# A three-stage language-model tower: where the attention step spreads its denominators and rounds its output, and how the token table starts

**Profiler page.** How to read it: one execution, slowest core, us unless ns; L and a number is a source line. 1 busy time by engine, 2 the same in 40 slices (tenths; PEclk the granted TensorE clock), 3 DMA queues, 4 the chain that set the end, 5 groups by cost and what they waited for, 6 DMA issues and landing times. The chain is left out here.

```text
span 823.7 us, 13045 instructions
## 1 busy us (share of the span) xinstructions
PE 730.2 (89%) x4192; PEld 393.9 (48%) x4217; DVE 521.7 (63%) x843; ACT 353.9 (43%) x509; POOL 189.9 (23%) x153
## 2 busy tenths in 40 slices
PE   5999999359998998998877987589999999999997
PEld 2444444235665665665544433334454445444443
DVE  1777688487777677676644677696526552655661
ACT  4676676224233224223233455465315661477320
POOL 2000000461121112112100766344302440044000
PEclk9999999587999999999888999699999999999999
DMA  7577973430000000000000111000010000000011
GB/s 235 163 216 258 246 233 119 148 103 2 1 1 0 0 0 0 0 0 0 1 1 25 52 51 51 26 0 0 1 39 13 0 0 26 26 0 0 1 51 51
DMA packets 25708, 44.07 MB, mean 54 GB/s; under 512 B 5168, under 2 KB 6992, under 8 KB 25680
## 3 DMA queue, kind: packets, MB, share of 16 engines
q1 hardware_dynamic: 24400, 39.52, 15.1%
q0 software_dynamic: 1280, 4.20, 1.6%
HBM read 31.12 MB, written 12.58 MB: 53 GB/s over the span
## 5 line engine op out<-in xcount | busy, mean ns | idle before, releaser
L429 PE MATMUL p_row<-h,act_t 128*128 128x512 f32 x256 | 116.3, 603 | 3.9 <-ACT act_t L286 3.9
L1115 POOL TENSOR_TENSOR wqkv_raw<-wqkv_raw 128x512 f32<-128x512 f32 x56 | 82.5, 1473 | 84.1 <-ACT wqkv_raw L1175 83.3
L1401 PE MATMUL ps_gate<-x_hi,w_gu_t 128*128 128x512 f16 x256 | 98.4, 384 | 3.5 <-ACT wqkv_raw L1170 2.0
L1401 PE MATMUL ps_gate<-x_lo,w_gu_t 128*128 128x512 f16 x256 | 98.4, 384 | 0.0
L1401 PE MATMUL ps_up<-x_hi,w_gu_t 128*128 128x512 f16 x256 | 97.5, 381 | 0.0
L1401 PE MATMUL ps_up<-x_lo,w_gu_t 128*128 128x512 f16 x256 | 97.4, 380 | 0.0
L1263 DVE TENSOR_TENSOR hid<-ps_up,wqkv_raw 128x512 f32 (+1 forms) x64 | 44.2, 691 | 76.0 <-PE ps_up L1401 38.0
L429 PEld LDWEIGHTS p_row<-h,act_t 128*128 128x128 f32 x256 | 47.5, 193 | 57.5 <-issue 52.1
L578 POOL TENSOR_TENSOR r_cos<-qk,rope 128x640 f32<-128x640 f32 x16 | 24.9, 1558 | 192.2 <-DVE qk L707 192.2
L624 ACT COPY scale<-ps_den 128x512 f32<-128x512 f32 x16 | 9.4, 586 | 131.8 <-PE ps_den L936 131.8
L1175 ACT ACTIVATE wqkv_raw<-hid 128x512 f32 (+1 forms) x64 | 40.3, 630 | 59.6 <-DVE hid L1263 58.4
(11 more groups left out here) (183 smaller groups left out, 1420.0 us busy)
## 6 DMA issues: line engine op xcount, KB each, us to landing
h<-in_L_tok_W_dram SPq DMA_DIRECT2D x8, 1024.0 KB, 8.4
h<-in_L_ffn_w_gate_up_dram SPq DMA_DIRECT2D x16, 512.0 KB, 6.2
token_table<-h SPq DMA_DIRECT2D x32, 256.0 KB, 3.8
qp_raw<-in_L_ffn_w_proj_dram SPq DMA_DIRECT2D x8, 512.0 KB, 3.5
out_dram<-wo_raw SPq DMA_DIRECT2D x16, 256.0 KB, 2.0
b_bc<-in_L_tok_b_dram SPq DMA_DIRECT2D x8, 256.0 KB, 6.2
wqkv_raw<-in_L_attn_Wq_dram SPq DMA_DIRECT2D x1, 1024.0 KB, 7.7
wo_raw<-in_L_attn_Wo_dram SPq DMA_DIRECT2D x4, 256.0 KB, 6.7
```

What stands on the lines that cost most here:

```text
L429: last = nc.tensor.matmul(p_row[:, j % 2], act_t[:, c % 2, m, j * P:(j + 1) * P], w2[:, c % 2, m], start=(m == 0), stop=(m == KD - 1))
L1115: nc.gpsimd.tensor_tensor(acc, acc, sq[:, b], ALU.add).then_inc(acc_done, 1)
L1401: last = nc.tensor.matmul(bank[:, b], w_gu_t[:, k, bass.ds(col, P)], x[:, m % 2, k], start=(k == 0 and x is x2_hi), stop=(k == KD - 1 and ...
```

**Starting point.**

| what | value |
|---|---|
| median of three executions | 830.36 us |
| the profiled execution's own time | 825.5 us |
| its span | 823.7 us |
| TensorE busy | 730.2 us (89%) |
| VectorE busy | 521.7 us (63%) |
| ScalarE busy | 353.9 us (43%) |
| GpSimd busy | 189.9 us (23%) |
| mean granted TensorE clock | 0.956 |

**Computes.**

```python
# token stage: 8 codebooks of 512 entries, 16 -> 512 -> 512
embeds = embed_table[ids]; cb = ids // 512
for k in range(8):
    h = gelu(embeds @ W1[k] + b1[k], exact) @ W2[k] + b2[k]
    out = out + where(cb == k, h, 0)
# attention, 16 query heads and 4 key/value heads of 32, causal over 128 tokens
h = h + attention(layernorm(h))     # rope on q and k, rounded to bfloat16; softmax, times 512**-0.5; @ Wo + bo
# feed-forward, weights quantised to three values in groups of 64
h = h + ((rms_norm(silu(x @ Wg.T) * (x @ Wu.T))) @ Wp.T)    # x = layernorm(h), 512 -> 2048 -> 512
```

**Change tried.** In attention, the product that spreads the inverted denominators is issued by TensorE in the middle of the query product instead of behind it, and both output products come before the transposes of the rotated queries and keys. VectorE inverts the denominators before it splits the maxima, multiplies and splits the output before it rotates, with the copy of the queries between the two; ScalarE rounds the output before it copies the maxima.

In the table phase, the first W2 block comes in four loads with a semaphore each, the first row product waits for one gelu and one load at a time, the order of the next loads is another, a gelu of one element is put at the head of ScalarE's work, and TensorE runs small products of the identity before the first transposes and behind the first hidden product.

```diff
@@ -124,6 +124,7 @@
         sb = lambda name, shape, dt=F32: ctx.enter_context(nc.sbuf_tensor(name, shape, dt))
         sem = lambda name: ctx.enter_context(nc.semaphore(name))
         ps = lambda name, shape, dt=F32: ctx.enter_context(nc.psum_tensor(name, shape, dt))
+        warm_s = sb("warm_s", [P, 1])
         emb_nat = sb("emb_nat", [P, CB, RB, E])
         emb_rep = sb("emb_rep", [P, 2, RB, P // E, E])
         w1_t = sb("w1_t", [P, CB, P])
@@ -154,7 +155,9 @@
         emb_in, w1_in, b1_in, ids_in = sem("emb_in"), sem("w1_in"), sem("b1_in"), sem("ids_in")
         emb_tr, emb_done = sem("emb_tr"), sem("emb_done")
         b1_tr, b1_ready = sem("b1_tr"), sem("b1_ready")
-        w2_in = [sem(f"w2_in{i}") for i in range(2)]
+        w2_first = [sem(f"w2_first{m}") for m in range(KD)]
+        w2_in = [sem(f"w2_in{c}") for c in range(CB)]
+        warm = sem("warm")
         b2_in = [sem(f"b2_in{i}") for i in range(2)]
         hid_done, gelu_done = sem("hid_done"), sem("gelu_done")
         row_mm, row_done = sem("row_mm"), sem("row_done")
@@ -181,7 +184,7 @@
         def _(sp):
             def load_w2(c):
                 wait(sp, row_mm, RB * (c - 1))
-                sp.dma_start(w2[:, c % 2], w2_rows[:, c]).then_inc(w2_in[c % 2], 16)
+                sp.dma_start(w2[:, c % 2], w2_rows[:, c]).then_inc(w2_in[c], 16)
 
             def load_b2(c):
                 wait(sp, row_done, RB * (c - 1))
@@ -217,11 +220,12 @@
                          emb.rearrange("(c p j) e -> p c (j e)", p=P, j=RB)).then_inc(emb_in, 16)
             for m in range(KD):
                 sp.dma_start(w1_t[ROWG * m:ROWG * m + E], W1[:, :, m * P:(m + 1) * P].rearrange("c e h -> e c h")).then_inc(w1_in, 16)
-            load_w2(0)
+            for m in range(KD):
+                sp.dma_start(w2[:, 0, m], w2_rows[:, 0, m]).then_inc(w2_first[m], 16)
+            load_b2(0)
             load_gate_up(0)
-            load_b2(0)
+            load_w2(1)
             load_gate_up(1)
-            load_w2(1)
             load_b2(1)
             for s in range(NT):
                 c = s // 2
@@ -247,6 +251,7 @@
 
         @block.gpsimd
         def _(pool):
+            nc.gpsimd.memset(warm_s[:], 0.0).then_inc(warm, 1)
             nc.gpsimd.memset(ident[:], 0.0).then_inc(ident_step, 1)
             pool.wait_ge(ident_step, 1)
             nc.gpsimd.affine_select(out=ident[:], in_=ident[:], compare_op=ALU.not_equal, fill=1.0, base=0,
@@ -312,6 +317,8 @@
                 act.wait_ge(wo_in, 16 * NG)
                 nc.scalar.copy(wo_hi[:, 2 * i:2 * i + 2], wo_raw[:, 2 * i:2 * i + 2]).then_inc(wo_hi_done, 1)
 
+            act.wait_ge(warm, 1)
+            nc.scalar.activation(warm_s[:], warm_s[:], ACT.Gelu)
             store_embedding(0)
             act.wait_ge(b1_ready, 1)
             for m in range(KD):
@@ -419,13 +426,16 @@
                 last.then_inc(hid_done, 1)
 
             def row(c, j):
-                if j == 0:
+                if j == 0 and c > 0:
                     pe.wait_ge(gelu_done, KD * (c + 1))
-                    pe.wait_ge(w2_in[c % 2], 16 * (c // 2 + 1))
-                    if c == 0:
-                        pe.wait_ge(b1_ready, 1)
+                    pe.wait_ge(w2_in[c], 16)
+                elif j == 0:
+                    pe.wait_ge(b1_ready, 1)
                 wait(pe, row_done, c * RB + j - 1)
                 for m in range(KD):
+                    if j == 0 and c == 0:
+                        pe.wait_ge(w2_first[m], 16)
+                        pe.wait_ge(gelu_done, m + 1)
                     last = nc.tensor.matmul(p_row[:, j % 2], act_t[:, c % 2, m, j * P:(j + 1) * P], w2[:, c % 2, m],
                                             start=(m == 0), stop=(m == KD - 1))
                 last.then_inc(row_mm, 1)
@@ -438,9 +448,16 @@
                     last = nc.tensor.transpose(p_q[:, n], q_out[:, u % 2, s * D + k * P:s * D + (k + 1) * P], identb[:])
                 last.then_inc(q_tr, 1)
 
+            def keep_busy(count):
+                with pe.Fori(0, count):
+                    for n in range(2):
+                        nc.tensor.matmul(p_row[:, 1, n * P:(n + 1) * P], ident[:], ident[:], start=True, stop=True)
+
+            keep_busy(3)
             transpose_embedding(0)
             pe.wait_ge(w1_in, 16 * KD)
             hidden(0)
+            keep_busy(2)
             for s in range(NT):
                 c, j = s // 2, 2 * (s % 2)
                 row(c, j)
@@ -633,10 +650,9 @@
                     deviations(4, NB, 4)
                 if not is_first(n):
                     store_scale(n - 1)
-                store_nmt(n)
-                if not is_first(n):
                     for half in range(2):
                         round_output(n - 1, half)
+                store_nmt(n)
                 for half in range(2):
                     exps(n, half)
                 if has_second(n):
@@ -768,13 +784,13 @@
 
             def step(n, b):
                 maxima(n)
+                if not is_first(n):
+                    invert(n - 1)
                 split_max(n)
                 if isinstance(n, int) and n < 2:
                     statistics(4 + 8 * n, 8 + 8 * n)
                     if n == 1:
                         add_epsilon(4, NB)
-                if not is_first(n):
-                    invert(n - 1)
                 if not is_last(n):
                     store_kv(n + 1, 1 - b)
                 if isinstance(n, int) and n == 1:
@@ -786,17 +802,16 @@
                 if second:
                     dve.wait_ge(h_done, n - 1)
                     nc.vector.bn_stats(h_stats[:, n - 2], h[:, n - 2]).then_inc(h_st, 1)
+                if not is_first(n):
+                    for half in range(2):
+                        output(n - 1, half)
                 if not is_last(n):
                     store_q(n + 1)
                 if not is_first(n):
                     for half in range(2):
-                        output(n - 1, half)
+                        split_output(n - 1, half)
                 if not is_last(n):
                     rotate_sin(n + 1)
-                if not is_first(n):
-                    for half in range(2):
-                        split_output(n - 1, half)
-                if not is_last(n):
                     rotate(n + 1)
                 if is_first(n):
                     statistics(8, 12)
@@ -856,8 +871,10 @@
                     last = nc.tensor.transpose(ps_x1[:, k * T:(k + 1) * T], xn[:, k * P:(k + 1) * P], ident[:])
                 last.then_inc(xt_mm, 1)
 
-            def product(out, c0, c1, done):
+            def product(out, c0, c1, done, midway=None):
                 for k in range(KD):
+                    if k == KD // 2 and midway is not None:
+                        midway()
                     for i, (x, w) in enumerate(((x_hi, wqkv_hi), (x_lo, wqkv_hi), (x_hi, wqkv_lo))):
                         last = nc.tensor.matmul(out, x[:, k], w[:, k, c0:c1], start=(k == 0 and i == 0),
                                                 stop=(k == KD - 1 and i == 2))
@@ -867,9 +884,9 @@
                 pe.wait_ge(xlo_done, n + 1)
                 product(ps_x1[:, 0:2 * KV], D, NQKV, kv_mm)
 
-            def project_q(n):
+            def project_q(n, midway=None):
                 wait(pe, qkt_out, n)
-                product(ps_x2[:], 0, D, q_mm)
+                product(ps_x2[:], 0, D, q_mm, midway)
 
             def transpose_qk(n):
                 pe.wait_ge(rot_done, n + 1)
@@ -952,8 +969,8 @@
                     values(n - 1, 1 - b)
                 if not is_last(n):
                     project_kv(n + 1)
-                    project_q(n + 1)
-                if not is_first(n):
+                    project_q(n + 1, None if is_first(n) else lambda: spread_inverse(n - 1))
+                else:
                     spread_inverse(n - 1)
                 transpose_max(n)
                 scores_t(n)
@@ -961,10 +978,9 @@
                     transpose_x(n + 2)
                 if not is_first(n):
                     output(n - 1, 0)
+                    output(n - 1, 1)
                 if not is_last(n):
                     transpose_qk(n + 1)
-                if not is_first(n):
-                    output(n - 1, 1)
 
             transpose_x(0)
             project_kv(0)
```

**After the run.** The edit saved 3.2% of the run time.

After the change the kernel takes 801.13 us (median of four executions, 800.59 to 802.21), the kernel before beside it 828.33 us (824.51 to 831.96). The ratio is 0.9684, with a 95% interval of 0.9641 to 0.9727: 27 us less. The profiled execution of after took 800.59 us, with a span of 798.8 us.

What follows compares the result with a forecast made beforehand. The prediction took TensorE's order of work, not its rate, to bound attention. From 830.4 us it took 23 us for attention and 3 us for the start, giving 804 us, between 797 and 813.

Steps and rivals of the forecast that it cites:

- The bound and the path: Attention: TensorE's order of work bounds; an earlier spread and low part remove its wait, 25.3 us over 15 steps.
- TensorE's order, and not its rate, bounds a step: Attention: TensorE stands still once per steady step, before the output product, until VectorE writes the low part; 1.61 us shown.
- I count 1.55 us in each of 15 steps: 23 us: Attention steps: the wait for the low part goes, saving 1.55 us in each of 15, 23 us in all.
- the rotation's sum would end in time: Attention step: the sum ends near 344.3, output products keep TensorE busy until about 345.0, so the transposes don't wait.
- the other side: Attention: the rotation comes after TensorE each step and more than refills the 25.3 us, about 840 us; slower given 0.02.
- about 3 us go: Table phase start: of 3.88 us idle before the first row product about 3 us go, and reach the end.
- the warming products cost under 1 us: Table phase: the few warming matmuls added on TensorE cost under 1 us.

**Why the prediction was right.**

The main cause of the measured 27 us is attention. The output of a block goes into its product as a rounded high part and a low part, the remainder. VectorE now writes the low part ahead of the rotation of the next queries and keys, from a scale (the inverted softmax denominators) that is spread early, so TensorE no longer stands still for it: that wait went from 25.3 us in 15 steps to 2.1 us in one. The attention changes alone took 22.9 us off the kernel, the table changes alone 4.7 us, and together they measured 27.2 us. The forecast was 804 us, with 23 us from attention and 3 us from the start; 801.13 us was measured. The bound and the path were named rightly. That attention's 23 us were met so closely is in part luck: the shorter steady step was worth only 13.5 us, and a gain that the forecast hadn't counted, at TensorE's clock, gave 6.7 us more in the trace. In what follows a step runs from one maximum search of VectorE to the next, and a steady step is one from the middle of attention at the full clock.

**TensorE's order, and not its rate, bounds a step: right.** The wait of 1.61 us in front of the output matmul went, as forecast, and the steady step fell from 15.59 to 14.69 us.

**"I count 1.55 us in each of 15 steps: 23 us": too much.** A steady step gave 0.90 us, or 13.5 us in 15 steps. The step of the argument that failed is that the rotation's sum would end in time for the transposes of the rotated queries and keys not to wait. They wait 0.71 us. The forecast had carried the durations of VectorE's operations over from the old order, and at the new places some are longer. The copy of the queries now comes just ahead of the low part, and GpSimd's cosine product starts when that copy ends, so it runs beside the low part. The second half of the low part took up to 1.78 us, where no half took over 0.43 us before. The sine product runs beside GpSimd's bias addition, as it did before. With GpSimd's two operations cut to 32 columns, and VectorE's work untouched, the low part's pair fell from 2.11 to 0.81 us, the sine product's from 1.99 to 0.94 us, the wait went, and the step was 13.73 us: even less than the forecast's 15.59 - 1.55 = 14.04 us.

The Trainium skill has this in "SBUF — State Buffer", section "Who interferes with whom": a VectorE instruction with two inputs in SBUF contends with a GpSimd instruction that reads SBUF, and the order of issue decides which of them is blocked. The trace agrees: the low part and the sine product have two inputs in SBUF and are stretched beside GpSimd's operations, while the multiplication by the scale, with one input in PSUM, took 0.76 us beside GpSimd's two operations before the change and 0.76 us with GpSimd idle after it. Had the forecast asked which operation now runs beside GpSimd's, it would have had the sign of this term.

**A gain that the forecast had not counted: the granted clock.** Before, 5 of the 15 steps took 17.05 to 18.70 us at a granted clock of 0.83 to 0.90, and the clock over the last 14 steps was 0.96; after, it was 1.00, and no step took over 15.8 us. The five were 9.3 us longer than five steady ones; the first steps of attention, which differ in both kernels, and the last take some of that back, and what is left of the 20.2 us that the 15 steps gave is 20.2 - 13.5 = 6.7 us. It was tested by itself: with the old attention and five products, whose result nothing reads, put into TensorE's wait, the steady step stayed at 15.6 us, and against the same kernel without these products the clock rose from 0.96 to 0.99 and the last 14 steps took 7.9 us less. With the new order but the spread left behind the query product, steady steps were longer than before (16.04 us), and yet the 15 steps took 240.0 us instead of 242.3 us, at a clock of 1.00 over the last 14.

**The early spread is needed together with the order.** With the spread moved alone the kernel took 838.29 us, 11.9 us more than before. VectorE still put the rotation ahead of the low part, and the rotation's sine product, which now starts closer behind GpSimd's cosine product, met both of GpSimd's operations; the wait for the low part grew to 2.34 us. The time is close to the 840 us that the forecast gave for the other side, but by another wait: there TensorE was to wait for the rotation, here for the low part behind it. With the order alone, the scale came late, and the wait moved to ScalarE's copy of the maxima, 1.23 us a step. Only both together shorten the step. Which of the moves on VectorE, ScalarE and TensorE that make up the order are needed was not run.

**The start: "about 3 us go", and the warming products cost under 1 us.** The time between the hidden product (with W1) and the first row product (with W2) fell from 3.88 to 0.95 us, so 2.9 us went, as forecast. The start gave more: the second row product begins 5.44 us earlier. The hidden product ends 0.8 us earlier, and the first row product takes 1.75 us less (3.67 instead of 5.42 us); the forecast had left both out, and had put the small products on the identity down as a cost only. Before, the first row product took half as long again as the next one (5.42 against 3.60 us), and now it takes as long as that; the hidden product fell from 2.09 to 1.14 us as well. That the identity products do this is argued from the durations, and was not run by itself. The granted clock of the profile is 1.00 for the first 20 us in both kernels, so it doesn't show the cause, which stays open. Of the 5.4 us, 4.7 us were measured at the end.

**What to carry to other kernels.**

When an operation of VectorE is moved, its duration isn't carried over from the old place: look at what GpSimd runs at the new one. A wait that comes back in every step of a TensorE loop can cost more than its length, since the granted clock fell in some of the steps with such a wait; filling it with useless products showed how much (7.9 us in 14 steps). And a reorder over several engines has to be judged as a whole: here each half alone lengthened the steady step, and the two together shortened it by 0.90 us.

**What the runs showed of the hardware.**

With one wait of TensorE of about 1.6 us in an attention step the granted clock fell in 5 of 15 steps, and with one of 2.34 us in every second step. It stayed full in the steady steps with two waits, of 1.23 and 0.77 us. What sets these apart was not settled here.

The part of the kernel behind the last maximum search, whose instructions are the same, took 405.5 us with the attention changes alone and 409.2 us after the whole change, at a mean granted clock of 0.98 and 0.96. Single terms under 4 us are therefore not read from one trace here.
